# The sources' products with the identity run as transpositions that add onto the destinations' sums

## The diff under test

In `pe_sources` the product of a gathered block with the identity gets the flag `is_transpose`, the form that `pe.transpose` uses elsewhere in the kernel (L1231, L1377, L1394, L1459). It still writes with `start=False`, so the block is added onto the sums that `pe_destinations` left in the bank. The number of calls, their operands, order and semaphores are as before.

```diff
                 for k in range(KH):
                     for t in range(HT):
                         last = pe.matmul(ps[:, 2 * b + k, t * P:(t + 1) * P], gath[at.u][:, b * HT + t, k * P:(k + 1) * P], ident[:],
-                                         start=False, stop=(t == HT - 1), skip_group_check=True)
+                                         start=False, stop=(t == HT - 1), is_transpose=True, skip_group_check=True)
                 last.then_inc(msg_ps[b], 1)
```

## The computation

```python
x = layernorm(x); x = x * rsqrt(mean(x*x) + 1e-6) * rms_w
x = x @ W_down                                  # 1024 -> 256
src, dst = concat(edges, self loops)
xl, xr = x @ Wl, x @ Wr                         # 4 heads of 64
msg = xl[src] + xr[dst]                         # per edge: 256 numbers
act = where(msg > 0, msg, 0.2 * msg)
e = einsum('ehd,hd->eh', act, att)
p = exp(e - segment_max(e, dst)[dst])
alpha = p / segment_sum(p, dst)[dst]
out = segment_sum(alpha * xl[src], dst) @ W_up  # added to the input
# then: layernorm, MLP and experts, added again
```

## Where the time went without the edit

| | |
|---|---|
| median of 3 runs | 1824.2 us (1816.87 to 1824.93) |
| the profiled execution: time, span | 1822.24 us, 1820.3 us |
| busy over the span: PE, DVE, ACT, POOL | 1643.6 (90%), 1310.6 (72%), 440.5 (24%), 466.1 (26%) us |
| stage of the visits, 145 to 830 us: PE, DVE, ACT, POOL busy of 685 us | 623.10, 545.52, 308.63, 439.20 us |
| granted TensorE clock in that stage | 0.99 |
| the stage behind it, 830 to 930 us: PE busy of 100 us, granted clock | 70.90 us, 0.81 |

### Profiler output for the unedited kernel

How to read it: one execution, slowest core, us unless ns; L and a number is a source line. 1 busy time by engine, 2 the same in 40 slices (tenths; PEclk the granted TensorE clock), 3 DMA queues, 4 the chain that set the end, 5 groups by cost and what they waited for, 6 DMA issues and landing times.

```text
span 1820.3 us, 27573 instructions
## 1 busy us (share of the span) xinstructions
PE 1643.6 (90%) x8989; PEld 1162.4 (64%) x9033; DVE 1310.6 (72%) x3739; ACT 440.5 (24%) x760; POOL 466.1 (26%) x466
## 2 busy tenths in 40 slices
PE   3948999999999999997879999998999999999997
PEld 2625666666666666664467877776667676676764
DVE  6655887787787788885637768677777676776864
ACT  0104444444444444441221121111010000000000
POOL 0028666666766666640000000000000000000000
PEclk9979999999999999998899999998999999999999
DMA  5024333333333333322210000132122111101131
GB/s 183 0 77 113 103 104 100 102 101 103 96 92 101 102 99 105 105 72 106 80 47 26 13 26 13 72 112 106 52 93 77 52 55 69 48 30 52 39 108 43
DMA packets 51846, 140.09 MB, mean 77 GB/s; under 512 B 14492, under 2 KB 18076, under 8 KB 51808
## 3 DMA queue, kind: packets, MB, share of 16 engines
q1 hardware_dynamic: 30688, 75.95, 12.3%
q0 software_dynamic: 21120, 63.66, 12.1%
HBM read 127.22 MB, written 12.35 MB: 77 GB/s over the span
## 4 chain that ended last, share of the span: by engine, by line
PE 47%; DVE 2%; PEld 1%; issue 1%; ACT 1%; DVEq 0%; PEldq 0%; DMA 0%; ACTq 0%; SPq 0%
PE ps L1468 14%; PE ps L1450 14%; PE ps L1413 11%; PE ps L1435 3%; PE ps L1385 2%; PE ps L1459 1%; PE ps L1422 1%; DVE arena L1164 1%; DVE arena L1172 1%; PEld ps L1450 1%; PE ps L1394 0%; PEld ps L1435 0%; ACT arena L615 0%; DVE xs L1030 0%; DVE xs L1190 0%
## 5 line engine op out<-in xcount | busy, mean ns | idle before, releaser
L508 POOL DMA_INDIRECT slot<-xl_rows,arena x176 | 205.2, 1166 | 51.1 <-issue 46.8
L1450 PE MATMUL ps<-arena,slot 128*128 (+1 forms) x960 | 212.7, 383 | 2.9 <-ACT arena L666 2.9
L1468 PE MATMUL ps<-slot,arena 128*128 128x512 f32 x480 | 210.1, 596 | 5.6 <-DVE arena L1184 3.2
L508 POOL DMA_INDIRECT arena<-xl_rows,arena x176 | 201.9, 1147 | 49.7 <-issue 45.2
L575 ACT ACTIVATE arena<-ps 128x512 bf16<-128x512 f32 x352 | 181.6, 604 | 126.8 <-PE ps L1316 126.8
L1450 PEld LDWEIGHTS ps<-arena,slot 128*128 128x128 f32 x960 | 183.4, 192 | 28.6 <-issue 3.7
L1334 PE MATMUL ps<-arena 128*128 128x260 f32 x704 | 180.9, 400 | 19.7 <-DVE arena L949 19.7
L1164 DVE SCALAR_TENSOR_TENSOR arena<-arena 128x128 f32<-128x128 f32 x640 | 171.5, 345 | 12.2 <-DMA arena<-comp_rows 8.3
L1334 PEld LDWEIGHTS ps<-arena 128*128 128x128 f32 x704 | 130.7, 195 | 60.2 <-DVE arena L949 41.5
L1468 PEld LDWEIGHTS ps<-slot,arena 128*128 128x128 f32 x480 | 91.7, 191 | 115.4 <-issue 111.3
L1172 DVE SCALAR_TENSOR_TENSOR arena<-arena 128x128 f32<-128x128 f32 x480 | 136.8, 347 | 8.9
(11 more groups left out here) (241 smaller groups left out, 2355.6 us busy)
## 6 DMA issues: line engine op xcount, KB each, us to landing
arena<-comp_rows SPq DMA_DIRECT2D x40, 576.5 KB, 3.7
arena<-in_dst SPq DMA_DIRECT2D x44, 512.0 KB, 4.2
slot<-in_down_t POOLq DMA_DIRECT2D x3, 2048.0 KB, 8.7
slot<-in_up POOLq DMA_DIRECT2D x3, 2048.0 KB, 8.2
comp_rows<-arena SPq DMA_DIRECT2D x10, 576.5 KB, 2.9
xs<-in_x SPq DMA_DIRECT2D x4, 1024.0 KB, 10.6
out<-xs SPq DMA_DIRECT2D x4, 1024.0 KB
arena<-xl_rows,arena POOLq DMA_INDIRECT x176
```

What stands on the lines that cost most here:

```text
L508: pool.indirect_dma_start(gath[u][:, t, :], None, xl_dram[:, :], bass.IndirectOffsetOnAxis(ap=idx[u][:, t:t + 1], axis=0)).then_inc(g_in[u ...
L1450: last = pe.matmul(banks(6, 2)[:, j * GT:(j + 1) * GT], dn_s[q][:, k, j * P:(j + 1) * P], hg[:, k, :], start=(k == 0), stop=(k == KD - 1))
L1468: last = pe.matmul(banks(2 + 2 * i + n), v_t[:, b, i * P:(i + 1) * P], up_s[q][:, b, n * 512:(n + 1) * 512], start=(b == 0), stop=(b == EB ...
```

## Timing with the edit

New time over old: 1.0159, so slower.

The change made the kernel slower: 1851.09 us median (1848.99 to 1855.17, 4 runs) against 1824.29 us (1816.87 to 1824.93, 4 runs), a ratio of 1.0159 with a 95% interval of 1.0127 to 1.0191. The profiled execution after took 1848.99 us with a span of 1847.0 us.

A forecast was written before the change was run, and what follows sets the result against it. The prediction took a ring through VectorE, TensorE and ScalarE to bound a visit. Half of the 44 visits gaining 0.2 us gave 4 to 5 us less, and it forecast 1818 us, 1804 to 1827 eight times in ten.

The forecast's parts named there:

- the ring of waits: In a visit: VectorE's maximum, TensorE's exponents, ScalarE's exponential, VectorE's weights, TensorE's sums and score rows, ScalarE's evictions, next maximum; ends last.
- the strongest way to a slower end: In the visits: TensorE's clock falls to 0.81, adding about 1.1 us a visit, 1870 us; slower by over 0.5% had 0.10.
- some 12.3 us of work in a visit of 15.6: TensorE's work in a visit after the change, near the busy share of the stage behind (70.90 of 100 us).
- 15.2 us and 1.5 us of waits: A visit at clock 0.81: 15.2 us of TensorE's work and some 1.5 us of waits, about 1.1 us more a visit.
- the price of a transposition: Sources' products in a visit: 16 transpositions take 1.91 us against 3.73 us, relieving TensorE of 1.82 us a visit.
- where the relief goes: Ahead of the exponents: only about 0.35 us can be won before TensorE waits for VectorE's maximum; little reaches the end.
- 4 to 5 us to gain out of 80: Over 44 visits TensorE is relieved of 80 us; half of the visits gaining 0.2 us each give 4 to 5 us.

## Looking back

### Why the prediction was wrong

- **The main cause.** The kernel got slower, 1851.09 for 1824.29 us, because TensorE's clock falls once in nearly every visit: its mean in the visits is 0.91 of full speed after the change and was 0.99 before. It falls behind the idle time that the change makes. With the sources done early, TensorE waits some 1.4 us for VectorE's maximum, where it waited 0.3 us before. Two shorter waits follow, some 0.50 and 0.29 us, much as before, and the first half of the weighted sums then runs at the lower level: 3.67 us in place of 2.03 in one visit, with a granted clock of 0.50 (2.4 to 1.2 GHz; single records of the sums go from 380 to 803 ns). These sums are on the ring of waits that sets the pace of a visit (maximum, exponents, weights, sums and score rows, next maximum). So the 37 of 43 visits with stretched sums take 16.79 us on the mean and the other six 15.75 us, and the mean of all grows from 15.88 to 16.64 us. Two kinds of run show that it is the relief of TensorE and not the transposition as such. The kernel before, with half of these products left out and no transposition in their place, took 1850.14 us at a clock of 0.91. With the transpositions kept and the gap filled with 1.60 or 1.53 us a visit of products or further transpositions that nothing reads, it took 1814.62 and 1814.02 us at 0.99 and 0.98. That is faster by 0.21% and 0.22% than the kernel before, which took 1817.42 us beside these runs (the intervals end at 0.02% and 0.01%).

- **The step that failed.** The prediction added up its 1818 us with TensorE's work in a visit at the old clock, and so put the fall of that clock at nothing in its sum. The fall costs a visit 0.76 us on the mean (16.64 for 15.88). The prediction had named it as the strongest way to a slower end, with 1870 us, but gave everything slower than half a per cent a chance of 0.10, and its range ended at 1827 us. The warning stood in the table of before: the stage behind the visits, with TensorE busy for 70.90 of 100 us, ran at 0.81. The prediction's own reading, some 12.3 us of work in a visit of 15.6, said that TensorE would stand idle for much more of a visit than before, and this should have moved the forecast, not only its tail. The trace of before even has three visits in which the clock fell, and they took 17.20 us where the others took 15.79. The way to 1870 us was not what happened either: it let all of TensorE's work run at 0.81 until it filled the visit, 15.2 us and 1.5 us of waits. That these 16.7 us lie near the measured 16.64 is luck. At the measured 0.91 the same sum is 12.3 / 0.91 + 1.5, some 15.0 us, which is no loss; the time is lost in one stretch of the ring at a clock of 0.50. Its total was too high mostly because it set out from a visit of 15.6 us, where the mean of before was 15.88.

- **What was right: the price of a transposition.** 16 transpositions were to take 1.91 us in place of 3.73 us, and took 1.91. The advice of the Trainium skill, "Perfetto Trace Analysis", section "Transposes", to run a logical transposition as one and not as a product, holds here for the operation (1.95 times as fast), and not for the kernel.

- **What was right: where the relief goes.** It was said that the exponents would wait for the maximum, and that ScalarE's second relu, which stands behind a factor that needs the same maximum, leaves 4 to 5 us to gain out of 80. The idle time in front of the exponents, between 200 and 850 us of the span, went from 11.8 to 56.5 us. In one visit after the change the second relu starts 0.11 us behind the start of the factor, though its messages had been ready for some 2.1 us. With the clock held up by the added products, the gain was 0.21%, 3.8 us of the 1817.42 us that the kernel before took beside them (its interval: 0.4 to 7.3 us). The filler takes some of TensorE's time itself, so this bears the estimate out without isolating it; a kernel with the clock up and the gap left empty wasn't tried. Nearest to it come the six visits of the changed kernel whose sums were not stretched: 15.75 us on the mean, and 15.79 us for such visits before.

- **The rival that fell.** The Trainium skill, "TensorE: Matmul & The Clock Gate", section "Part 4: PE-mode transpose", says that the full clock doesn't engage for transpositions, since they don't count as busy in the same way. The runs here don't agree, for transpositions among other products: a kernel with 28 transpositions a visit ran at a clock of 0.98, and one with none in the visits and half of the products ran at 0.91. The same page of the Trainium skill, section "A second HAM failure mode: psum-queue depth-cycling", tells of a kernel in which frequent short idle times between groups of products make the clock swing; this trace agrees, with waits of 1.41, 0.50 and 0.29 us ahead of the fall in one visit. What the runs don't tell apart is whether the one long gap does it or the sum of work in a visit: both fillers put back both.

### What to carry to other kernels

Before TensorE is relieved in a stage where another engine ends the ring, ask how long it will then stand idle and what runs right behind that wait: if the granted clock falls there, and the work behind it is on the ring, the relief costs more than it brings. A neighbouring stage of the same trace, with a lower busy share and a lower granted clock, is a place to read the risk, and so are single rounds of the stage itself in which the clock already fell. Move the relieved work or the order so that the gap closes, and judge a faster operation by the granted clock and by the length of the work behind its gap, not by its own row alone.

### What the runs showed of the hardware that was not expected

- Idle times of TensorE as short as 1.4, 0.5 and 0.3 us in a visit of 16.9 us went with a fall of the clock from 2.4 to 1.2 GHz in 37 of 43 visits. With the 1.4 us filled down to 0.43 or 0.47 us on the mean, and the other two waits about as they were, it was 6 and 5 of 43; in the kernel before, with 0.29 us, it was 3.
- Work whose result nobody reads made the kernel faster: 1.60 us of it a visit, and the ratio to the kernel before went from 1.0159 to 0.9979.
- A float32 transposition can add onto sums that are already in a PSUM bank; it took the same 1.91 us for 16 as those that write a bank afresh.
